# Router, one-hot tables, weight folding and the first tile rearranged ahead of the tile loop of a mixture-of-experts kernel

## The edit

All of it lies in the preparation and the first tile. The normalization of the input is shared: VectorE takes two of four images, ScalarE the others. ScalarE squares every second group of tokens. The router runs in two halves of the columns, the first between the token groups; column sums and ranks are computed among the folds of the first pair of experts. The one-hot tables are built in four quarters of 16 pairs by wide comparisons, in two buffers, one of which lies in the room of w2, whose load moves behind the last product of the tables; ScalarE scales the number table. The expert of each tile comes from one comparison and one sum. The high parts of the weights (wt_high) are all made by ScalarE. The indices of the scatter are computed behind tile 0, the router's weights behind the tile loop. Tile 0 is turned by seven TensorE transposes straight from its gathered rows. TensorE also runs products that nothing reads (keep_warm) while it waits for the first tile.

```diff
+        w2_words = w2_sb[:, :, :, :].rearrange("p e j c -> p (e j c)")
+        hot_rows_sb, hot_nums_sb = (
+            [v.bitcast(BF16).rearrange(how, **dims) for v in (here, late)]
+            for here, late, how, dims in (
+                (arena[:, sq_at:sq_at + 64 * HOT], w2_words[:, 0:64 * HOT], "p (n r) -> p n r", dict(r=128)),
+                (arena[:, last_whole:last_whole + HOT * TILES], w2_words[:, 64 * HOT:(64 + TILES) * HOT],
+                 "p (n v t) -> p n v t", dict(v=2, t=TILES))))
...
                     sp.dma_start(columns_of[:, b, h, :], zeros).then_inc(hoods_stored, 16)
-            sp.wait_ge(xt_ready, 1)
...
-                if t < TURN:
-                    sp.wait_ge(fold_ready, E * J - 3 + 2 * t)
-                    sp.wait_ge(filled, N_FILLED - 1 + t)
+                if t <= TURN:
+                    sp.wait_ge(fold_ready, E * J)
+                    sp.wait_ge(filled, N_FILLED)
...
-
-            for t in range(TILES):
+                    sp.dma_start(*quarter(t, a)).then_inc(moved[t % TURN], 16)
+
+            move(1)
+            sp.wait_ge(slot_ready, INVERT)
+            sp.dma_start(w2_sb[:, :, :, :], w2).then_inc(ld["w2"], 16)
+            for t in range(2, TILES):
                 move(t)
 
...
+            def next_low_of(e):
+                pool.wait_ge(next_high_act, e + 1)
+                pool.tensor_tensor(wt_next_low[:, e, 0:NEXT, :], wt[:, e, 0:NEXT, :], wt_next_high[:, e, :, :],
+                                   ALU.subtract).then_inc(next_low, 1)
...
+                        if i == PAIRS - 1:
+                            next_low_of(s // 2)
...
+                if t == SLOT:
+                    pool.wait_ge(hood_turned, 1)
+                elif t > SLOT:
+                    pool.wait_ge(moved[(t - SLOT) % TURN], 16 * QUART * ((t - SLOT) // TURN + (t - SLOT) % TURN))
...
+                    pool.wait_ge(fold_ready, E * J)
...
+            pool.wait_ge(index_ready, 2)
...
+            act.wait_ge(gshift_ready, 1)
+            for q in range(GL):
+                at = slice(q * W // GL, (q + 1) * W // GL)
+                for b in range(GN_DVE, B):
+                    v = columns(x0_sb)[:, at, b * H:(b + 1) * H]
+                    last = act.activation(v, v, ACT.Identity, scale=grstd[:, 0, b:b + 1], bias=gshift[:, b:b + 1])
+                last.then_inc(gn_act, 1)
...
+                if g % 2 == 0:
+                    if g >= SQUARES:
+                        act.wait_ge(tok_summed, g - SQUARES + 1)
+                    act.activation(part(sq, g % SQUARES * GW * C, [GW, C]), tok[:, :, 0:C], ACT.Square)
...
+                for s in chunks:
+                    if i == 0 and s == 2:
+                        act.wait_ge(tvar_in, 1)
+                        act.activation(tsd[:, :], tvar[:, :], ACT.Sqrt).then_inc(tsd_out, 1)
...
+                    if n + 1 in INVERT_BEFORE[:-1]:
+                        number_parts(INVERT_BEFORE.index(n + 1))
                     copy_low(n)
+                    if n >= E * J - 1 - SPLIT_EARLY and n < E * J - 1:
+                        next_high_of(n - (E * J - 1 - SPLIT_EARLY))
...
+            def number_parts(q):
+                act.wait_ge(hot_paired, q + 1)
+                v = hot_nums_sb[q % 2][:, :, 0, :]
+                act.activation(v, v, ACT.Copy, scale=cst_col(PART_NO)).then_inc(hot_ready, 1)
...
+                    if i == 0 and s == CHUNKS - 2:
+                        sum_columns()
+                    if i == 0 and s == CHUNKS - 1:
+                        rank_chosen()
+                    fold(i, s, nth(i, s)[0] - 1 if s else None)
                     if s == 0:
...
+            keep_warm(7, 6)
+            pe.wait_ge(index_ready, 1)
+            keep_warm(7, 3)
+            pe.wait_ge(filled, N_FILLED - 1)
+            pe.wait_ge(gathered[0], 16)
+            first_row = rows_sb[0].rearrange("p (m k) -> p k m", k=KC)
+            for k in range(KC):
+                last = pe.transpose(ps[:, k // KA, k % KA * 128:(k % KA + 1) * 128], first_row[:, k, :], ident)
+            last.then_inc(hood_turned, 1)
+            keep_warm(7, 2)
...
-                    pe.wait_ge(next_low, E - SPLIT_FIRST)
-                    pe.wait_ge(next_low_pooled, SPLIT_FIRST)
+                    pe.wait_ge(next_low, E)
+                if t == 2:
+                    pe.wait_ge(ld["w2"], 16)
...
+            def route(h):
+                at = slice(h * W // 2, (h + 1) * W // 2)
+                logits, keys = lg[:, at, :], key[:, at, :]
+
+                def over_w(v):
+                    return v.unsqueeze(1).to_broadcast([P, W // 2, E])
+
+                def over_e(v):
+                    return v.unsqueeze(2).to_broadcast([P, W // 2, E])
+
+                step(dve.tensor_tensor(logits, logits, over_w(bg_sb[:, :]), ALU.add))
+                for c in range(TOP):
+                    step(dve.tensor_reduce(top[:, c, at], logits, AX.X, ALU.max))
+                    step(dve.tensor_tensor(keys, logits, over_e(top[:, c, at]), ALU.is_equal))
+                    step(dve.tensor_tensor(keys, keys, over_w(priority), ALU.mult))
+                    step(dve.tensor_reduce(kmax[:, at], keys, AX.X, ALU.max))
+                    step(dve.tensor_tensor(hot[:, c, at, :], keys, over_e(kmax[:, at]), ALU.is_equal))
+                    if c == 0:
+                        step(dve.scalar_tensor_tensor(logits, hot[:, 0, at, :], LOW, logits, ALU.mult, ALU.add))
+                dve.tensor_tensor(chosen[:, at, :], hot[:, 0, at, :], hot[:, 1, at, :], ALU.add).then_inc(chosen_ready, 1)
...
+            def invert(q):
+                pe.wait_ge(hot_ready, q + 1)
+                for n in range(HOT):
+                    last = mm(ps[:, 0, 0:2 * TILES], hot_rows_sb[q % 2][:, n, :], hot_nums_sb[q % 2][:, n, :, :].rearrange("p v t -> p (v t)"),
+                              q == 0 and n == 0, q == INVERT - 1 and n == HOT - 1)
+                last.then_inc(slot_ready, 1)
+
+            def sum_columns():
+                pe.wait_ge(chosen_ready, 2)
+                pe.wait_ge(filled, 3)
+                pe.wait_ge(k_halved, 2)
+                for h in range(2):
+                    last = mm(ps[:, 0, h:h + 1], chosen_flat[:, h * 128:(h + 1) * 128], ones[:, :])
+                last.then_inc(colsum_ready, 1)
+
+            def rank_chosen():
+                pe.wait_ge(colsum_copied, 1)
+                for h in range(2):
+                    mm(ps[:, 0, 128:128 + W * E], colsum[:, h, :], cst_half(COL_BEFORE + 2 * h, 2), h == 0, False)
+                mm(ps[:, 0, 128:128 + W * E], cst_half(BEFORE), chosen_flat, False, True)
+                for h in range(2):
+                    last = mm(ps[:, 0, E:2 * E], colsum[:, h, :], same_expert[:, :], h == 0, h == 1)
+                last.then_inc(rank_ready, 1)
+
...
+                s = part(sq, g % SQUARES * GW * C, [GW, C])
+                if g % 2:
+                    v = xt[:, 1 + g * GW:1 + (g + 1) * GW, 0:C]
+                    step(dve.tensor_tensor(s, v, v, ALU.mult))
+                dve.tensor_reduce(tvar[:, g * GW:(g + 1) * GW], s, AX.X, ALU.add).then_inc(tok_summed, 1)
+                if g == NG // 2 - 1:
+                    route(0)
+            dve.wait_ge(tok_summed, NG)
             step(dve.tensor_scalar(tvar[:, :], tvar[:, :], 1.0 / C, EPS, ALU.mult, ALU.add))
             dve.sem_inc(tvar_in, 1)
+
+            fold_pair(0, range(CHUNKS - 2, CHUNKS))
+            route(1)
+            dve.tensor_tensor(tw[:, 1, :], top[:, 0, :], top[:, 1, :], ALU.subtract).then_inc(gap_ready, 1)
...
+            def scale_tokens(h):
+                at = slice(h * W // 2, (h + 1) * W // 2)
+                v = xt[:, 1 + h * W // 2:1 + (h + 1) * W // 2, 0:C]
+                dve.tensor_tensor(v, v, trstd[:, at].unsqueeze(2).to_broadcast([P, W // 2, C]), ALU.mult).then_inc(xt_ready, 1)
+
+            scale_tokens(0)
+            fold_pair(1, range(2))
...
+            dve.tensor_copy(tile_half, tile_no[:, :])
+            dve.scalar_tensor_tensor(row_half, tile_no[:, :], -128.0, pos[:, :], ALU.mult, ALU.add).then_inc(row_ready, 1)
+            scale_tokens(1)
+            fold_pair(1, range(2, CHUNKS - 2))
...
-            fold_pair(2, range(CHUNKS - 2))
-            dve.wait_ge(k_halved, 1)
-            for h in range(TOP):
-                at = slice(h * W, (h + 1) * W)
-                for n in range(h * W, (h + 1) * W - HOT_POOL):
-                    dve.tensor_scalar(hot_row[:, n, :], cst_half(SLOT_ROW), row_no[:, n:n + 1], n + 1.0, ALU.is_equal, ALU.mult)
-                if h == 0:
-                    fold_pair(2, range(CHUNKS - 2, CHUNKS))
-                else:
-                    fold_pair(3, range(CHUNKS - 2))
-                if h:
-                    dve.wait_ge(slot_ready, h)
-                dve.tensor_tensor(hot_num[:, :, 1, :], cst(TILE_NO)[:, 0:TILES].unsqueeze(1).to_broadcast([P, W, TILES]),
...
+            def match(out, rows, numbers, q):
```

(137 more changed lines are left out.)

181 lines of the change are left out of this document (46 added, 135 removed).

## The program it belongs to

```python
# B=4, C=96, H=W=32, E=8 experts, inner width 384; _gn normalizes over groups of three channels
def expert(x, g, b, W1, B1, DW, BDW, W2, B2):
    xn = (x - x.mean(axis=1)) / sqrt(x.var(axis=1) + EPS) * g + b
    h = einsum('bchw,ic->bihw', xn, W1) + B1
    h = gelu(depthwise_3x3(h, DW) + BDW)
    return einsum('bihw,ci->bchw', h, W2) + B2
g = _gn(x)
probs = softmax(einsum('bchw,ec->behw', g, wg) + bg, axis=1)
vals, idx = top_k(probs, 2);  tw = vals / vals.sum()
x = x + sum over k of tw[k] * expert[idx[k]](g)
# second layer: 1x1 conv 96 to 24 of _gn(x); 8 channels 1x1, 8 through a fractional Fourier
# transform, 8 through rfft2, mixed on magnitude and phase; 1x1 conv 24 to 96; added to x
```

## Baseline

| | before |
|---|---|
| time of the profiled execution | 566.5 us |
| its span | 564.7 us |
| busy PE / DVE / ACT / POOL | 479.8 / 402.0 / 196.7 / 218.9 us |
| granted TensorE clock, mean | 0.959 of full speed |
| first product of the tile loop | at 122.43 us |

### Its profile

How to read it: one execution, slowest core, us unless ns; L and a number is a source line. 1 busy time by engine, 2 the same in 40 slices (tenths; PEclk the granted TensorE clock), 3 DMA queues, 4 the chain that set the end, 5 groups by cost and what they waited for, 6 DMA issues and landing times.

```text
span 564.7 us, 10180 instructions
## 1 busy us (share of the span) xinstructions
PE 479.8 (85%) x2778; PEld 423.8 (75%) x2779; DVE 402.0 (71%) x676; ACT 196.7 (35%) x476; POOL 218.9 (39%) x251
## 2 busy tenths in 40 slices
PE   0378675339999999999999999999999996988786
PEld 0366664239999999999999999999999993565543
DVE  4699899947777777777777777777777742954864
ACT  0045774413333333333233333333333312334244
POOL 0305635313344444333444444333433227983000
PEclk9997988859999999999999999999999999789999
DMA  8506900277767666566665656665666437200003
GB/s 231 168 0 134 197 10 2 70 202 197 216 202 206 197 198 200 197 201 203 191 203 194 201 190 201 201 196 185 211 200 198 140 95 237 97 2 0 2 0 111
DMA packets 58257, 85.89 MB, mean 152 GB/s; under 512 B 8389, under 2 KB 49477, under 8 KB 58007
## 3 DMA queue, kind: packets, MB, share of 16 engines
q1 hardware_dynamic: 49540, 50.29, 29.7%
q0 software_dynamic: 7952, 35.23, 21.0%
q10 hardware_dynamic: 738, 0.05, 0.1%
HBM read 42.84 MB, written 10.13 MB: 94 GB/s over the span
## 4 chain that ended last, share of the span: by engine, by line
PE 68%; DVE 20%; DMA 5%; issue 2%; ACT 2%; POOL 2%; SPq 0%; ACTq 0%; DVEq 0%; POOLq 0%
PE ps L846 62%; PE ps L973 4%; DVE arena L1334 3%; DMA lnb_sb<-in_ln_b 3%; DVE hood L1255 2%; DVE arena L1236 2%; DVE tile_e L1351 1%; DMA hood<-hood 1%; DVE stats L1207 1%; PE ps L908 1%; DVE arena L1341 1%; DVE tvar L1268 1%; PE ps L1174 1%; DMA hood<-hoods,src_idx 1%; DVE hood L1469 1%
## 5 line engine op out<-in xcount | busy, mean ns | idle before, releaser
L846 PE MATMUL ps<-wt_parts,hood_parts 128*128 x852 | 186.3, 354 | 17.4 <-DVE hood_parts L1437 17.4
L846 PEld LDWEIGHTS ps<-wt_parts,hood_parts 128*128 128x128 f32 x852 | 144.6, 191 | 18.4 <-issue 17.9
L573 POOL DMA_INDIRECT mixed<-loop_sb,dst_idx x71 | 70.1, 987 | 177.7 <-DVE loop_sb L1427 173.7
L1421 DVE STREAM_TRANSPOSE ps<-hood 128x896 f32<-128x896 f32 x71 | 130.3, 1836 | 11.1 <-DMA hood<-hood 6.7
L729 ACT ACTIVATE loop_sb<-ps 128x384 f32<-128x384 f32 x71 | 34.9, 491 | 225.5 <-PE ps L846 225.5
L1431 DVE COPY loop_sb<-ps 128x384 f32<-128x384 f32 x71 | 39.6, 557 | 69.2 <-PE ps L973 62.7
L846 PEld LDWEIGHTS ps<-w_sb,loop_sb 128*128 128x128 f32 x426 | 58.5, 191 | 19.6 <-issue 1.0
L846 PE MATMUL ps<-wt_high,hood_parts 128*128 x284 | 73.0, 338 | 0.0
L568 POOL DMA_INDIRECT hood<-hoods,src_idx x48 | 47.7, 995 | 32.4 <-DMA hood<-hood 13.3
L846 PE MATMUL ps<-w_sb,loop_sb 128*128 x426 | 57.2, 270 | 0.7 <-DVE loop_sb L1431 0.7
L846 PE MATMUL ps<-wt_whole,loop_sb 128*128 x142 | 57.2, 484 | 0.0
(11 more groups left out here) (245 smaller groups left out, 643.5 us busy)
## 6 DMA issues: line engine op xcount, KB each, us to landing
hood<-hood SPq DMA_DIRECT2D x192, 112.0 KB
hood<-loop_sb SPq DMA_DIRECT2D x92, 112.0 KB
hoods<-turn SPq DMA_DIRECT2D x4, 1164.0 KB, 17.1
tail<-mixed SPq DMA_DIRECT2D x8, 384.0 KB, 5.9
arena<-in_x SPq DMA_DIRECT2D x4, 384.0 KB, 6.8
w_sb<-in_w SPq DMA_DIRECT2D x1, 1152.0 KB, 14.3
hood<-in_x SPq DMA_DIRECT2D x1, 1152.0 KB, 7.1
out<-hood SPq DMA_DIRECT2D x6, 192.0 KB, 2.1
```

What stands on the lines that cost most here:

```text
L573: pool.indirect_dma_start(mixed[:, :], bass.IndirectOffsetOnAxis(ap=dst_idx[:, t:t + 1], axis=0), res[:, t % RING, :], None).then_inc(scat ...
L846: return pe.matmul(o, lhsT, rhs, start=first, stop=last, **more)
L1421: dve.transpose(turned.rearrange("p (k i t) -> p t k i", k=KC, t=QUART), quarters_sb[s % TURN].rearrange("p (t j k) -> p t k j", t=QUART, ...
```

## A guess before measuring

VectorE, ending last in the first 122 us ahead of the tile loop, was taken as the bound: 24 us saved, less 3 for fold waits, plus 3 at the first tile, less 3 for w2, gives 21 off: 546 us, 537 to 555.

## On the chip

New time over old: 1.0256, so slower.

The changed kernel took 581.37 us (median of 5 runs) against 568.41 us for the kernel before in the same session: a ratio of 1.0256, 95% interval 1.0225 to 1.0287. It is 13 us slower where 21 us less were forecast. The profiled execution took 584.82 us with a span of 583.0 us; it was the slowest of the five, 3.5 us over the median, and that of the kernel before (566.5 us) was 1.9 us under its median, so the two traces overstate the loss by some 5 us.

What follows compares the result with a forecast made beforehand.

Steps and rivals of the forecast that it cites:

- 24 us that it saves there: Preparation ahead of the tile loop: the savings on VectorE's path, taken together, come to some 24 us.
- first gather at 86 us: End of the preparation: the first gather would come near 86 us instead of 106.8 us.
- 3 us for fold waits: Preparation: 3 us taken off the 24 us saved, for waits for weight folds in VectorE's order.
- The head: Start of the preparation: token scaling 4.4 us less, lnb_sb wait 2.5 us less, squares and stall about 4 us less.
- The wide comparisons: One-hot rows in the preparation: four comparisons of 2048 elements take 9 us instead of 16.7 us, 8 us less.
- the expert table: Preparation on VectorE: the expert table's 6.4 us become about 1.2 us, 5 us less.
- The number tables: Preparation on VectorE: 5.0 us and a cheap scaling become eight operations, about 10 us, 3 us more.
- From the last count to the gather's indices: End of the preparation: eight index steps move behind tile 0 and five vanish, 3 us less.
- turning tile 0 on TensorE: Gather to first product: TensorE turns tile 0 itself; counted as 3 us gained, not 8, since tile 1 needs its moves.
- the late load of w2: Start of the loop: the w2 load, now between the moves of tiles 1 and 2, takes back about 3 us.
- tile 0's 6.6 us against 4.5 us at full clock: First tile: in the kernel before, tile 0 took 6.6 us instead of 4.5 us at full clock.
- The other side: Preparation and tiles 1 and 2: starved folds and late w2 load start the loop no earlier than 122 us; 570 us; slower 0.03.

## Afterwards

### Why the prediction was wrong

**The main cause.** The change put work that waits for another engine into the queues on which the weight folding depends, and then made the gather wait for the folding. ScalarE scaled each quarter of the number table between its copies of the folds, and TensorE waited for it before the next fold. GpSimd had three subtractions, which wait for ScalarE's high parts, between its last products, which TensorE needed. TensorE's products of the last quarter stood behind the last fold, where the kernel before had its last table products ahead of the copies of the last six folds. ScalarE's first copy of the last fold came at 115.2 us instead of 103.9 us, and the gather was issued at 122.7 us instead of 106.8 us. With the subtractions put behind all products the kernel took 576.8 us instead of 581.4; with VectorE scaling the table besides, 565.6 us; with the last quarter ahead of the last two folds, the indices ahead of VectorE's last two copies of weights and the subtractions behind the first three gathers as well, 558.6 us. The kernel before took 566.8 to 568.4 us. So it was the order of the work, and the engine of one scaling, that turned the gain into the loss.

**The step that failed.** The prediction laid the preparation out as one stream of VectorE and added up 24 us that it saves there, with 3 us taken off for fold waits. That put the first gather at 86 us; it was issued at 122.7 us. The term "3 us for fold waits" failed most. From 60 to 122 us VectorE waited 27.9 us for TensorE, where the kernel before had one such wait of 1.0 us (waiting engine, its tile and line, waited for, us in total, times, longest):

```profile
DVE wt_whole L1433 <- PE ps L948: 14.3, 2, 11.0
DVE hood L1301 <- PE ps L885: 8.9, 2, 7.7
DVE turn L1441 <- PE ps L885: 4.7, 1, 4.7
```

The first is for the last two folds, whose weights VectorE now copies ahead of the indices; the second is mostly for a product that TensorE had queued behind a quarter; the third is for the products of the last quarter. The savings were too large as well: VectorE's busy time from 20 us to the indices fell from 80.3 to 69.1 us, by 11 us, partly because some of its operations ran twice as long beside GpSimd. Its tables were complete at 99.2 us, not near 80, and then 23.5 us passed until the first gather, most of them folds. In the kernel before, the last table's products ran at 93.0 us, and VectorE's expert table and index steps beside the last folds, so that the gather at 106.8 us did not wait for the folds; tile 0 came 17 us behind their end at 105.7 us. The path from the last quarter through the last fold is new, and the prediction had no term for it. With the last quarter ahead of the last two folds the gather came at 98.5 us, 4.9 us before the folds ended.

**What held.** The head: the router ended 8.5 us earlier, where the steps ahead of it had been priced at 11. The wide comparisons took 9.7 us where 9 were said, the expert table 1.5 us instead of the 1.2 said. The number tables took 12.2 us where 10 were said. From the last count to the gather's indices passed 1.7 us instead of the 5.1 to the end of all indices, where 3 less had been said (eight steps moved as said, but three vanished, not five). These savings are inside the 558.6 us of the reordered kernel.

**The first tile.** The prediction gave 3 us for turning tile 0 on TensorE and took 3 us back for the late load of w2. From the first gather to the first turn of hidden values passed 22.2 us before and 23.7 us after, so the two together cost 1.5 us in these traces, where they had been said to cancel. With the load cut to a sixteenth the kernel took 579.05 us, 2.3 us less by the medians and 0.8% less by the ratios to the kernel before. Tile 0 was early (its products began 8.1 us behind the first gather, where it had been 15.7), but the loop then stood 9.3 us for tile 1, which still goes through gather, moves and VectorE's turn. The prediction also set tile 0's 6.6 us against 4.5 us at full clock, but these are unlike sets of 26 products. TensorE's first twelve products of the loop took 3.81 us in the kernel before, at a granted clock of 0.55, and 2.38 us in the changed one at 1.00, so the low clock had cost 1.4 us there. In the reordered kernel of 558.6 us TensorE ran products that nothing reads from 103.5 to 111.5 us, ahead of the transposes of tile 0, and they stand in its chain that ended last: more may be gained there, but it was not tried.

**The other side.** The prediction's way to a slower kernel, "the interleaved tables starve the folds and the late w2 load holds tiles 1 and 2", named the larger mechanism first and a small one second: giving the folds free passage on ScalarE and GpSimd was worth 15.8 us (581.4 to 565.6), the w2 load 2.3 us by the medians. It put the time at 570 us, and 581.4 were measured. It was given a chance of 3 in 100, and no row on ScalarE, GpSimd or the pace of the folds was in the sum. The trace of the kernel before had the last five folds 1.75 us apart, each with a copy that TensorE waits for; that is where an added operation should have been priced.

What is left open: how much of the 22.8 us each part has by itself. Moving the subtractions behind all products gave 4.5 us by the medians where 9 were expected, and a first gather 7.8 us earlier in the profiled executions, but its interval is 1.8 points wide and overlaps with that of the changed kernel. VectorE's scaling gave 11.2 us on top of that, clear of noise; whether ScalarE could keep the scaling in another place of its queue was tried only for one quarter (one fold earlier, 572.8 instead of 576.8 us, with overlapping intervals). The last step, from 565.6 to 558.6 us, made three moves at once. And TensorE's low clock during the stops (0.50 from 96 to 108 us, where it had been 1.00) made each fold longer too; that share was not separated.

### What to carry to other kernels

When several engines build one thing by turns, lay out each engine's queue, and ask of every operation that is moved into it: what does it wait for, and who is waiting for what stands behind it? An operation given to an idle engine is free only if its input is there when its turn comes; put it behind everything that others wait for, or give it to the engine that makes its input (the scaling cost VectorE four operations, 6.3 us together, and the kernel came down 11 us). And before pricing savings on the engine that ends last, look at what the new order makes it wait for: here the folds had ended 17 us ahead of the first tile and did not stand in the chain that ended last, until the last quarter of the tables was put behind them.

### What the runs showed of the hardware that was not expected

An operation of VectorE and one of GpSimd that met on SBUF took turns. From the changed kernel's trace:

```profile
73.46 1.65 POOL L560 TENSOR_TENSOR hood<-nat_sb,dw_sb 128x873 f32<-128x873 f32 x1
73.50 2.81 DVE L1404 TENSOR_TENSOR w_sb<-w_sb,turn 128x1136 bf16<-128x1136 bf16 x1
...
75.06 1.29 POOL L559 COPY wef_late<-bdw_sb 128x1 f32<-128x1 f32 x1
...
90.24 1.34 DVE L1404 TENSOR_TENSOR arena<-arena,turn 128x1136 bf16<-128x1136 bf16 x1
91.42 0.20 POOL L559 COPY wef_late<-bdw_sb 128x1 f32<-128x1 f32 x1 [9.67 <-ACT nat_sb L676]
```

The same multiplication takes 1.34 us alone and 2.81 us when it starts 0.04 us behind a GpSimd product; a copy of one column by GpSimd takes 0.20 us alone and 1.29 us beside the multiplication, and ends with it. The Trainium skill, "SBUF — State Buffer", section "SBUF: two separate sides", says that VectorE and GpSimd share a port pair as an exclusive lock which a VectorE operation with two SBUF inputs also takes against a reading GpSimd operation, and that the loser is blocked for the whole instruction. These rows agree: 1.65 us of product and 1.34 us of multiplication are 2.99 us one after the other, and the pair took 2.85 us.

TensorE's slow stretch moved and did not go away. In the kernel before, the granted clock was 0.50 (1.2 GHz) from 116 to 122 us, while TensorE stood idle, and its first twelve products of the loop took 3.81 us instead of the 2.38 us that they took in the changed kernel at 1.00 (2.4 GHz). In the changed kernel it was 0.50 from 116 to 120.6 us, and 0.90 from 122 to 130 us, while TensorE ran the products that nothing reads; TensorE then stood idle 9.3 us behind tile 0, and from 140 to 147 us the clock was 0.50 again:

```profile
core 0: us, PE busy (x) PEld busy (x) DVE busy (x) ACT busy (x) POOL busy (x), PEclk, DMA share, GB/s
...
122.00:130.00 8.00, 8.00 (x27) 4.65 (x26) 5.09 (x8) 2.05 (x5) 5.23 (x5) 0.90 0.51 151
...
140.00:147.00 7.00, 2.89 (x10) 2.80 (x11) 3.04 (x4) 1.96 (x6) 0.94 (x1) 0.50 0.92 197
```

Tile 1's first six products took 2.29 us; in the reordered kernel, where they followed tile 0 after 1.4 us of idle time, they took 1.30 us. So 1.4 us were gained on tile 0 and 1.0 us given back on tile 1. No run leaves out the products that nothing reads, so what they did for the clock is not shown by itself.
